# Feature-interaction tower: ReLU results stored with the embedding position last, and summed from there

### What is the reference?

```python
e = stack of 39 table lookups                      # (1024, 39, 16): batch, field, embedding position d
x = h = e
for i in range(3):                                 # layers 0, 1, 2; S = 128 maps each
    out = relu(einsum('bfd,bgd,fgs->bsd', x, h, W[i]) + b[i])
    if i != 2: h, direct = out[:, :64], out[:, 64:]
    else:      direct = out
    outs.append(direct)
z = sum(concatenate(outs, axis=1), axis=-1)        # the sum over the 16 positions d
y = MLP(concatenate([z, dense_ctx]))               # 272 -> 512 -> 256 -> 1
```

### What does the change do?

`r01` and `r2` get the shape (rows, b, d) with d last. ScalarE still reads `acc` in its order (d, b), and writes each element to its place in (b, d): neighbours in the order of writing lie 16 floats apart. VectorE reduces over the last dimension, now 16 floats that lie side by side; before, they lay 32 floats apart. Counts, sizes, semaphores and the order on every engine stay.

```diff
-        r01 = sb("r01", [P, 2, N])
-        r2 = sb("r2", [P, N])
+        r01 = sb("r01", [P, 2, B, D])
+        r2 = sb("r2", [P, B, D])
...
-                nc.vector.tensor_reduce(sum01[:, m, k], r01[:, c % 2].rearrange("p (d b) -> p b d", b=B), AX.X,
+                nc.vector.tensor_reduce(sum01[:, m, k], r01[:, c % 2], AX.X,
                                         ALU.add).then_inc(r01_summed, 1)
...
-                nc.vector.tensor_reduce(sum2[:, m, k], r2[:].rearrange("p (d b) -> p b d", b=B), AX.X,
+                nc.vector.tensor_reduce(sum2[:, m, k], r2[:], AX.X,
                                         ALU.add).then_inc(r2_summed, 1)
...
             def relu(out, src, rows, col):
-                return nc.scalar.activation(out, src[rows, :], ACT.Relu, bias=bias[rows, col:col + 1])
+                return nc.scalar.activation(out, src[rows].rearrange("p (d b) -> p d b", b=B) if len(out.shape) == 3 else src[rows, :], ACT.Relu, bias=bias[rows, col:col + 1])
...
+            def by_d(ap):
+                return ap.rearrange("p b d -> p d b")
...
-                return relu(r01[high_rows, c % 2, :], acc_of(0, c), high_rows, 0)
+                return relu(by_d(r01[high_rows, c % 2]), acc_of(0, c), high_rows, 0)
...
-                relu(r2[:], src, slice(0, S), 2).then_inc(acc_copied, 1)
+                relu(by_d(r2[:]), src, slice(0, S), 2).then_inc(acc_copied, 1)
...
-                relu(r01[low_rows, c % 2, :], src, low_rows, 1).then_inc(acc_copied, 1)
+                relu(by_d(r01[low_rows, c % 2]), src, low_rows, 1).then_inc(acc_copied, 1)
```

### What did one profiled run look like?

One profiled execution on the slowest core, in us unless ns is written; L12 is line 12 of the kernel. 1 busy time (PEld: TensorE's weight loads), 2 busy tenths in 40 slices (PEclk: granted clock), 3 DMA queues, 4 the chain that ended last, 5 costly groups with the idle time before them and its releaser, 6 DMA issues.

```text
span 1406.7 us, 13037 instructions
## 1 busy us (share of the span) xinstructions
PE 1243.6 (88%) x4272; PEld 820.9 (58%) x4272; DVE 1205.5 (86%) x933; ACT 834.8 (59%) x960; POOL 1031.9 (73%) x519
## 2 busy tenths in 40 slices
PE   0679999998999989999999989999899998999977
PEld 0346656665566656566566656666565665665654
DVE  1569999999996999999997799999999699999971
ACT  1355665666664666666656665656666456666651
POOL 7647778877786887787787688788877588774541
PEclk9889999999999999999999999999999999999988
DMA  5764554554445454445544345544554345554100
GB/s 154 161 146 95 123 119 97 111 123 110 95 92 112 85 123 109 95 86 123 121 98 108 78 90 123 121 97 108 123 115 96 79 95 109 123 115 94 31 1 1
DMA packets 78939, 143.64 MB, mean 102 GB/s; under 512 B 45326, under 2 KB 50694, under 8 KB 74775
## 3 DMA queue, kind: packets, MB, share of 16 engines
q1 hardware_dynamic: 68487, 140.16, 44.0%
q0 software_dynamic: 10240, 2.64, 2.6%
q10 hardware_dynamic: 144, 0.01, 0.0%
HBM read 138.50 MB, written 4.26 MB: 101 GB/s over the span
## 4 chain that ended last, share of the span: by engine, by line
PE 70%; ACT 11%; POOL 6%; issue 5%; DMA 4%; DVE 3%; SPq 0%; ACTq 0%; DVEq 0%; POOLq 0%
PE acc L433 18%; PE acc L444 17%; PE acc L446 16%; PE acc L445 16%; ACT hb L538 6%; POOL zl L292 4%; ACT zh L535 3%; DVE zl L364 2%; DMA ly<-x_rows 2%; POOL xg L284 2%; ACT r L538 1%; PE misc L467 1%; DMA xa<-x_rows 1%; PE misc L462 1%; PE misc L461 1%
## 5 line engine op out<-in xcount | busy, mean ns | idle before, releaser
L292 POOL TENSOR_TENSOR zl<-zs,zh 128x1536 fp32r<-128x1536 f32 x192 | 671.2, 3497 | 265.6 <-ACT zh L535 262.8
L444 PE MATMUL acc<-zh,ws 128*128 128x512 f32 (+1 forms) x1024 | 480.0, 469 | 108.3 <-DVE zl L364 100.4
L433 PE MATMUL acc<-zp,wp 128*128 128x512 f32 (+1 forms) x960 | 444.8, 599 | 26.2 <-DVE zp L349 26.2
L445 PE MATMUL acc<-zl,ws 128*128 128x512 f32 (+1 forms) x1024 | 419.0, 409 | 0.0
L446 PE MATMUL acc<-zh,ws 128*128 128x512 f32 (+1 forms) x1024 | 418.5, 409 | 0.0
L284 POOL DMA_INDIRECT xg<-in_table,index x320 | 359.1, 1122 | 75.6 <-issue 68.7
L535 ACT CAST zh<-zs 128x1536 fp32r<-128x1536 f32 x192 | 283.4, 1476 | 173.3 <-PE acc L446 133.4
L354 DVE TENSOR_TENSOR zs<-xa,hb 128x1536 f32<-128x1536 f32 x192 | 335.3, 1746 | 26.3 <-issue 12.7
L364 DVE TENSOR_TENSOR zl<-zd,zh 128x1024 fp32r<-128x1024 f32 (+1 forms) x224 | 273.4, 1220 | 87.4 <-ACT zh L535 86.6
L535 ACT CAST zh<-zd 128x1024 fp32r<-128x1024 f32 (+1 forms) x224 | 226.3, 1010 | 190.8 <-DVE zd L359 189.9
L444 PEld LDWEIGHTS acc<-zh,ws 128*128 128x128 f32 (+1 forms) x1024 | 201.5, 197 | 214.0 <-issue 137.7
(11 more groups left out here) (32 smaller groups left out, 145.8 us busy)
## 6 DMA issues: line engine op xcount, KB each, us to landing
xa<-x_rows SPq DMA_DIRECT2D x128, 640.0 KB, 9.5
ly<-x_rows SPq DMA_DIRECT2D x96, 320.0 KB
lx<-x_rows SPq DMA_DIRECT2D x96, 160.0 KB
xg<-in_table,index POOLq DMA_INDIRECT x320, 3.5
x_rows<-xt SPq DMA_DIRECT2D x64, 40.0 KB, 4.0
wt<-in_wt SPq DMA_DIRECT2D x2, 512.0 KB, 15.9
zp<-in_w SPq DMA_DIRECT2D x1, 960.0 KB, 7.1
wt<-in_w SPq DMA_DIRECT2D x1, 960.0 KB, 9.6
```

The source lines that it names most:

```text
L292: nc.gpsimd.tensor_tensor(zl[:, slot, 0:op.tiles], zs[:, n % POOL_RING, 0:op.tiles], zh[:, slot, 0:op.tiles].bitcast(F32), ALU.subtract).t ...
L433: last = nc.tensor.matmul(out, wp[layer][:, at + j, :], zp[0:rows, n % PLAIN_RING, j, :], start=(first and j == 0), stop=(final and j == o ...
L444: nc.tensor.matmul(out, low, zhj, start=(first and j == 0), stop=False)
L445: nc.tensor.matmul(out, high, zlj, start=False, stop=False)
```

### What were the times without the change?

| what | value |
|---|---|
| time, median of 3 | 1408.79 us (1408.46 to 1410.24) |
| the profiled execution's own time / its span | 1408.48 us / 1406.7 us |
| busy: TensorE matmul / VectorE / GpSimd / ScalarE | 1243.6 / 1205.5 / 1031.9 / 834.8 us |
| chain of waits: PE / ACT / POOL / issue / DMA / DVE | 70 / 11 / 6 / 5 / 4 / 3 % |
| ScalarE into `r`, 96 instructions | 65.4 us busy |
| VectorE reductions `sum<-r`, 32 + 32 instructions | 33.2 + 33.0 us busy |

### What was predicted before the run?

The prediction took TensorE to set the time, with its recurring gap at each layer 2 made by ScalarE's chain. To 1408.5 us it added 32 x 0.25 = 8 us for the strided write, giving 1417 us, range 1406 to 1423.

### Faster or slower?

Change in run time: +1.0%.

The changed kernel takes 1424.21 us (median of 5, 1422.96 to 1424.98) against 1410.24 us of the kernel before, timed beside it. The two medians differ by 14.0 us; the ratio reported with them is 1.0104, 95% interval 1.0094 to 1.0115, which is 14.7 us. The profiled execution took 1424.58 us, its span is 1422.8 us.

A forecast was written before the change was run, and what follows sets the result against it.

The forecast's parts named there:

- The gap at each layer 2 is made by ScalarE's chain, and one `r` lies in it.: At layer 2's start TensorE waits for VectorE's subtraction, held 0.95 us by ScalarE; the chain includes one changed `r` a chunk.
- VectorE's shorter reductions are worth near zero.: VectorE's reductions save 0.33 us each, about 21 us busy, but this only lengthens its wait for ScalarE: near zero time.
- The prediction's way to a faster kernel: Write free, products earlier, casts leave ScalarE sooner at the gap: 0.15 us a chunk, 1404 us; faster by over 0.2%: 0.13.
- The write costs 0.25 us more.: ScalarE's strided write at layer 2's start takes 0.25 us more an instruction: 32 x 0.25 = 8 us, 1417 us.
- 0.33, as much as the strided read: ScalarE's strided write costs 0.33 us more, growing each layer 2 gap: 32 x 0.33 = 10.6 us, about 1419 us.
- free: ScalarE's write with a stride of 16 floats costs nothing extra, so the time stays near 1408.5 us.
- The two other strided writes add nothing.: The other two `r` of a chunk stand where ScalarE has idle time, and add nothing.
- Each gap's growth reaches the end undiminished.: Each of the 32 layer 2 gaps grows by the write's added cost, counted in full: 32 x 0.25 = 8 us.

### Why the prediction had the direction and the cause right, and the size too small

The change made the kernel slower by 14 us (1424.21 against 1410.24) because ScalarE's write of `r01` at the start of layer 2, which stands between TensorE and its next work, went from 0.68 to 1.12 us and lengthened TensorE's gap there from 2.83 to 3.23 us in nearly all of the 32 chunks (in the chunks with a piece of the MLP, from 2.19 to 2.67). With that one of the three writes put back side by side the kernel took 1409.7 us against 1409.16 of the kernel before; with only that one strided it took 1421.25.

- *The gap at each layer 2 is made by ScalarE's chain, and one `r` lies in it.* Right. Beside the two runs just named, it is shown by the one that kept every strided write, moved that `r` behind the cast that VectorE's subtraction waits for, and held the load of `xa` back so that it could not run into the gathers: gap 2.26 us and 1397.72 us, against 1424.21 for the change.
- *VectorE's shorter reductions are worth near zero.* The forecast saved 0.33 us each; 0.36 was measured, 23 us in all. With all writes side by side and the reductions contiguous the kernel was 2 us faster than before, and none of that lies in the chunks, whose 31 periods sum to 1272.59 against 1272.74 us. Near enough right, for the reason given: of those 23 us, 5 lengthened VectorE's waits for ScalarE's casts (86.6 to 91.8 us) and 15 its idling ahead of the products `zs` (12.7 to 27.9), which by the program need ScalarE's `hb`. The prediction's way to a faster kernel, products that start earlier and so pull the casts ahead, did not open either: the first product started 1.40 us after `hb` did instead of 1.62, and the gap stayed at 2.83 us.
- *The write costs 0.25 us more.* This is the step that failed. It was a mean of "0.33, as much as the strided read" and "free", and so a size that neither case has (and at three quarters of 0.33 it leans to the first by more than the "little" that the prediction says). The write cost 0.45 us more at 64 rows and 0.50 at 128, more than the read saved. In the gap 0.40 of it arrived, since the next cast begins 0.93 us after the `r` instead of 0.58 and takes 0.05 us longer: 32 x 0.40 = 12.8 us where the sum had 8.
- *The two other strided writes add nothing.* Right in the chunks. With these two strided and the third side by side the kernel took 1409.7 us, with all three side by side 1407.05; but the 31 chunks took 1272.58 and 1272.59 us, and 2.6 us of the difference of the profiles lie at the program's end, at a granted clock of 0.71 against 0.76. That strided writes make the end longer is not shown: with all three strided, the `r` moved and the load held, it took 50.44 us at 0.76, as short as with none.
- The terms by runs: 1421.25 - 1407.05 = 14.2 us for the write in the chain, 1409.7 - 1407.05 = 2.65 for the two others, 1407.05 - 1409.16 = -2.1 for the reductions, in all 14.7; 14.0 was measured by the two medians, 14.7 by the ratio of 1.0104. The range ended at 1423 because it was laid around the averaged price. With 0.40 us in each gap the prediction's own sum gives 1408.5 + 12.8 = 1421.3 us. Most of what is left of 1424.21 is a part for which it had no term: in the profiles the final MLP took 26.4 us at a granted clock of 0.61 instead of 24.1 at 0.72, and why is open.
- *Each gap's growth reaches the end undiminished.* True only as a mean. In chunks with a granted clock of 1.00 the period stayed at 39.79 us, as the wait for GpSimd fell from 0.98 to 0.58 us; at 0.96 it grew from 40.17 to 40.57. But of 31 chunks 8 ran at 1.00 before and 6 after, and 2 fell to 0.92 (41.8 us), so that the mean growth was 13.1 / 31 = 0.42 us all the same.

The Trainium skill, "SBUF — State Buffer", section "Door 1: The DMA port swizzle", says that SBUF works in lines of 16 bytes and that each access that crosses to a new line pays a penalty. This case's traces agree for reads (1.04 us at 128 bytes between neighbours, 0.67 us side by side) and for writes (1.14 us at 64 bytes, 0.68 us side by side). That the lines are the cause is not shown, and which stride is the first to cost was not tried.

### What carries over to other kernels?

A layout change moves cost from the reader to the writer, or back, so ask first which of the two stands in the chain that ends the bottleneck engine's wait: here 23 us saved on an engine that waits bought nothing in the chunks, and 0.45 us on the other cost 0.40 a chunk. When a cost is either there or not, forecast one of the cases and put the other in the range; their mean is a time that no case gives. And when a chain gets shorter, look at what starts sooner for it: a large load that gets in front of a small gather can take the gain back, and a wait that holds the load cost nothing here (1423.36 us with it alone, 1424.21 without), since its data were not needed yet.

### What did the runs show of the hardware?

- ScalarE's write of 512 floats per row to places 16 floats apart took 1.14 us (64 rows) and 1.18 us (128 rows) against 0.68 us side by side; with the same two-dimensional pattern given in the program and neighbours side by side it took 0.68 us. The strided write cost more than VectorE's strided read (0.45 and 0.50 against 0.36 us).
- VectorE's product of layer 0 into PSUM (`zd<-lx,ly`, 120 x 1024), which the change does not touch, took a mean of 1.93 us before and 1.59 us after: 0.35 x 32 = 11 of the 31.8 us that VectorE's busy time fell by. It took 1.58 us where the two writes outside the chain were strided and the one in it was not, and 1.93 to 1.94 us where those two were side by side, whatever the third. So it goes with those two writes; how was not tried.
- With four `xa` loads of 640 KB each started 0.25 to 0.33 us ahead of a small gather, the transpose that needs its rows was held in 16 of 24 chunks, and started 10.1 to 12.7 us after the gather; in the other 8 the rows were there by 9.9 us. Holding the loads until the gathers had landed ended all of these waits.
